# Routed experts in tiles of 128 slots, each expert's weights loaded and split once

## The chip, the cores and the metric

The kernel runs on one NeuronCore of one Trainium2 chip. The metric is the device time of one execution in microseconds, the median of some runs. TensorE (PE in the profile) multiplies, VectorE (DVE), ScalarE (ACT) and GpSimd (POOL) work on elements, SyncE (SP) issues DMAs. PEld is TensorE's weight load; a q behind an engine's name (PEldq, SPq) is its sequencer, the part that executes waits, register arithmetic, branches and the issue of instructions.

## The reference

Two blocks on an activation of 4 x 512 tokens with 512 channels, all in float32: a WKV scan and a mixture-of-experts FFN, then a cross attention and an FFN with emulated fp8. The change lies in the mixture of experts:

```python
shared = _swiglu(x, wg_s, wu_s, wd_s) * RATIO
affinity = jax.nn.sigmoid(jnp.einsum('bsh,eh->bse', x, centroids))
_, top_idx = jax.lax.top_k(affinity + gate_bias, 2)          # K = 2 of E = 16 experts
top_aff = jnp.take_along_axis(affinity, top_idx, axis=-1)
weights = top_aff / (top_aff.sum(-1, keepdims=True) + EPS)
mask = (jax.nn.one_hot(top_idx, E) * weights[..., None]).sum(-2)
for e in range(E):                                           # wg, wu: 512 x 256; wd: 256 x 512
    routed = routed + mask[..., e:e + 1] * _swiglu(x, wg[e], wu[e], wd[e])
```

with `_swiglu(x, wg, wu, wd) = silu(x @ wg) * (x @ wu) @ wd`. The 2048 tokens make 4096 (token, expert) pairs, and how many go to which expert is known only when the kernel runs.

## The kernel before

The kernel is a row of stages with a barrier of all engines between them. Every float32 operand of a matmul is split into two bf16 parts, high and low, and a product takes three matmuls (high x high, high x low, low x high).

`stage_kv` (long before the change's main part) also fills the DRAM tensor `slot_rows` with zeros, 31 DMAs of 256 rows on SP. `stage_route` normalises the tokens, computes the affinities, picks two experts for each token and gives each pair a slot: an expert's slots are consecutive and are padded to whole tiles of `SLOTS` = 256, so that 31 tiles always suffice. VectorE computes this in a chain of small dependent steps, at whose end `w_rows` holds, for each tile, the rows of `w_table` with its expert's weights. `stage_shared` computes the shared expert, and POOL scatters the tokens' rows into `slot_rows` (a row is 512 high and 512 low bf16 values).

`stage_routed` walks the 31 tiles, whether they are filled or not; an expert with several tiles has its weights loaded and split again for each. For tile i:

- SP loads the 256 slot rows (`xr`, 512 KB).
- POOL's `fetch` copies the tile's column of `w_rows` to `row` and issues an indirect DMA of the expert's 3072 float32 columns (1.5 MB) to `w_f` (double buffered).
- ACT's `weights` rounds them to bf16 in three pieces of 1024 columns (`w_hi`); POOL's `low` subtracts for the 2048 gate and up columns, DVE's `down_low` for the 1024 down columns (`w_lo`).
- PE's `transposes` turns the slot rows with 16 matmuls against an identity into PSUM (`pt`); ACT's `x_high` and DVE's `x_low` copy them out (`xT`).
- PE's `gate_up` makes the two 128-row halves f of gate and up: 48 matmuls of 256 columns in all. ACT's `silu`, DVE's `hidden`, ACT's `hidden_high` and DVE's `hidden_low` make the hidden activations and their two parts.
- PE's `down` makes the output rows, 12 matmuls of 512 columns; DVE's `copy_out` copies them to `y`, and ACT's `store` issues the DMA to `slot_out`.

The order on PE is written out by hand: `gate_up(i, f=0)`, `transposes(i + 1)`, `down(i - 1)`, `gate_up(i, f=1)`. `walk` is a hardware loop with two tiles in its body; the tile's number is a register there, and so are the values that the waits compare with. The addresses of the matmuls are constants. `stage_combine` then gathers each token's two output rows from `slot_out` and adds them, weighted, to the activation.

Of the kernel before, what the change touches and what calls it, by code (L numbers as in the profile page):

```python
# [5 lines left out]
F32 = mybir.dt.float32  # L6
# [526 lines left out]
SLOTS = 256  # L533
SUB = SLOTS // P
# [5 lines left out]
def stage_route(nc, X, xnT, rows, share, slot, w_rows, ident, centroids, gate_bias, ff_part, scales, inv_w, gu, dn,  # L540
# [7 lines left out]
    with ExitStack() as stack:  # L548
        m = Names(nc, stack, "route")
        wide = [P, NT, E_ROUTED]  # L550
        cent = m.sb("cent", [P, KC, E_ROUTED], F32)
# [8 lines left out]
        row_no = m.sb("row_no", [P, TILES_R], F32)  # L560
# [34 lines left out]
        with nc.Block() as block:  # L595
# [28 lines left out]
            def _(pool):  # L624
# [4 lines left out]
                pool.iota(row_no[:, :], [[0, TILES_R]], base=0, channel_multiplier=1,  # L629
# [16 lines left out]
            def _(dve):  # L646
# [84 lines left out]
                done.mark(dve.tensor_scalar(owner[:, :], owner[:, :], E_ROUTED - 1.0, float(P), ALU.min, ALU.mult))  # L731
                done.wait()
                done.mark(dve.tensor_tensor(owner[:, :], owner[:, :], row_no[:, :], ALU.add))
                done.wait()
                done.mark(dve.tensor_copy(w_rows[:, :], owner[:, :]))
# [193 lines left out]
def stage_routed(nc, slot_rows, slot_out, w_rows, w_table):  # L929
# [6 lines left out]
    assert TILES_R % 2 == 1  # L936
    with ExitStack() as stack:
        m = Names(nc, stack, "routed")
        w_f = [m.sb(f"w_f{j}", [P, W_ROW], F32) for j in range(2)]
        w = [[m.sb(f"w_{h}{j}", [P, W_ROW], BF16) for h in ("hi", "lo")] for j in range(2)]  # L940
        row = [m.sb(f"row{j}", [P, 1], U32) for j in range(2)]
        xr = [m.sb(f"xr{j}", [P, SUB, 2 * C], BF16) for j in range(2)]
        xT = [[m.sb(f"xT_{h}{j}", [P, KC, SLOTS], BF16) for h in ("hi", "lo")] for j in range(2)]
        act_g = [m.sb(f"act_g{f}", [P, SLOTS], F32) for f in range(FC)]
        hid = [m.sb(f"hid{f}", [P, SLOTS], F32) for f in range(FC)]
        hid_p = [[[m.sb(f"hid_{h}{f}{j}", [P, SLOTS], BF16) for h in ("hi", "lo")] for f in range(FC)]
                 for j in range(2)]
        y = [m.sb(f"y{j}", [P, SUB, C], F32) for j in range(2)]
        pt = [m.ps(f"pt_{h}", [P, KC, SLOTS], BF16) for h in ("hi", "lo")]
        pg = [m.ps(f"pg{f}", [P, 512], F32) for f in range(FC)]  # L950
        pu = [m.ps(f"pu{f}", [P, 512], F32) for f in range(FC)]
        py = [m.ps(f"py{s}", [P, C], F32) for s in range(SUB)]
        ident_bf = m.sb("ident", [P, P], BF16)

        made = m.sem("made")
        x_loaded = [m.sem(f"x_loaded{j}") for j in range(2)]
        w_loaded = [m.sem(f"w_loaded{j}") for j in range(2)]
        stored = [m.sem(f"stored{j}") for j in range(2)]
        t_ready = m.sem("t_ready")
        xt_hi = m.sem("xt_hi")  # L960
        xt_lo = m.sem("xt_lo")
        gu_hi = m.sem("gu_hi")
        gu_lo = m.sem("gu_lo")
        dn_hi = m.sem("dn_hi")
        dn_lo = m.sem("dn_lo")
        turn = m.sem("turn")
        row_ready = m.sem("row_ready")
# [9 lines left out]
        def walk(eng, first, last, turn_of):  # L977

            i = first
            if i % 2:  # L980
                turn_of(i, 1)
                i += 1
            with eng.Fori(0, (last + 1 - i) // 2) as m2:
                for j in range(2):
                    turn_of(2 * m2 + i + j, j)
            if (last + 1 - i) % 2:
                turn_of(last, last % 2)

        with nc.Block() as block:
            @block.sync  # L990
            def _(sp):
                def load(i, j):
                    sp.wait_ge(t_ready, i + 1)
                    sp.dma_start(xr[j][:, :, :], slot_rows[bass.ds(i * SLOTS, SLOTS), :]
                                 .rearrange("(s p) c -> p s c", p=P)).then_inc(x_loaded[j], 16)

                walk(sp, 0, TILES_R - 1, load)

            @block.tensor
            def _(pe):  # L1000
                pe.sem_inc(t_ready, LEAD)
                pe.sem_inc(pu_ready, 2 * FC)
                pe.sem_inc(y_ready, 2 * SUB)
                pe.wait_ge(made, 2)

                def transposes(i, j):
                    pe.wait_ge(x_loaded[j], 16 * ((i - j) // 2 + 1) if isinstance(i, int) else 8 * (i - j) + 16)
                    pe.wait_ge(xt_hi, i + LEAD)
                    pe.wait_ge(xt_lo, i + LEAD)
                    for h in range(2):  # L1010
                        for s in range(SUB):
                            for k in range(KC):
                                ins = pe.transpose(pt[h][:, k, s * P:(s + 1) * P],
                                                   xr[j][:, s, h * C + k * P:h * C + (k + 1) * P], ident_bf[:, :])
                    ins.then_inc(t_ready, 1)

                def gate_up(i, j, f):
                    if f == 0:
                        pe.wait_ge(gu_lo, i + 1)
                        pe.wait_ge(xt_hi, i + 1 + LEAD)  # L1020
                        pe.wait_ge(xt_lo, i + 1 + LEAD)
# [1437 lines left out]
```

## Time and profile before

| | us |
|---|---|
| time, median of 3 runs | 1838.59 (1835.06 to 1839.79) |
| the profiled execution | 1838.83, its span 1837.2 |
| PE busy | 1486.7 (81%) |
| DVE, ACT, POOL busy | 1356.6, 1066.1, 805.5 |
| routed stage, first to last matmul of its weights | 485.1 to 769.6 |
| mean granted TensorE clock of the span | 0.881 |

The span runs from the first to the last instruction. Busy shares are means over stages with different limits, so the routed stage is read by itself. A granted clock of 1.00 is TensorE's level of 2.4 GHz, 0.50 that of 1.2 GHz; a stretch between them has parts at either.

### The profile page before, as it was taken

The numbers are of one execution on the slowest core, as the hardware profiler recorded it, in microseconds if no ns is written. First come the engines' busy times: TensorE is split into PE (matmuls) and PEld (weight loads), VectorE is DVE, ScalarE is ACT, GpSimd is POOL, SyncE is SP. The second block draws the span as 40 slices with busy tenths as digits, with TensorE's granted clock in tenths as the row PEclk, the third lists the DMA queues.
The fourth block names the chain that finished last, engine by engine and source line by source line (L and its number), as shares of the span: only waits on it lengthen the run. The fifth ranks groups of instructions, "written<-read, shape, count | busy, mean of one in ns | idle before, by whom it ended". The sixth has DMA issues, their size and how long they took to land. (4 is left out here: it accounts for less than half of the span.)

```text
span 1837.2 us, 35647 instructions
## 1 busy us (share of the span) xinstructions
PE 1486.7 (81%) x9974; PEld 875.3 (48%) x9974; DVE 1356.6 (74%) x2341; ACT 1066.1 (58%) x1917; POOL 805.5 (44%) x637
## 2 busy tenths in 40 slices
PE   4768955799599999704899999999999998806766
PEld 2433435344477777502455555555555555403322
DVE  6996765788477777574488778877877777476698
ACT  3545655222355555304677777777777777344685
POOL 3773657610355555465655336534643543012000
PEclk9558965899799999955999999999999999957988
DMA  4107930642577777452265555555554555310111
GB/s 166 35 29 253 330 121 0 235 143 74 212 283 283 284 288 285 159 165 75 55 133 120 102 102 125 120 104 103 121 126 97 103 104 108 70 46 0 45 47 46
DMA packets 336618, 243.21 MB, mean 132 GB/s; under 512 B 277553, under 2 KB 289841, under 8 KB 330930
## 3 DMA queue, kind: packets, MB, share of 16 engines
q1 hardware_dynamic: 317394, 152.41, 32.7%
q0 software_dynamic: 10736, 73.93, 10.6%
q10 hardware_dynamic: 8432, 16.25, 2.3%
q8 instruction: 18, 0.29, 0.1%
q14 instruction: 38, 0.31, 0.1%
HBM read 121.96 MB, written 53.48 MB: 95 GB/s over the span
## 5 line engine op out<-in xcount | busy, mean ns | idle before, releaser
L1817 ACT ACTIVATE att_prob<-att_s,att_low 128x512 f32<-128x512 f32 x256 | 184.3, 720 | 166.6 <-DVE att_low L1882 165.8
L1891 DVE SCALAR_TENSOR_TENSOR att_p<-att_prob,att_inv,att_p 128x512 bf16<-128x512 f32 x256 | 230.2, 899 | 5.7 <-ACT att_p L1824 1.8
L1882 DVE CUSTOM_DVE_ANT_0 att_s<-att_bank_s,att_nmask 128x512 f32<-128x512 f32 x256 | 175.6, 686 | 58.0 <-PE att_bank_s L1720 55.7
L1734 PE MATMUL att_bank_o<-att_pT,att_V_hi 128*128 128x128 bf16 x2048 | 200.8, 220 | 2.5 <-DMA att_pT<-att_p 2.5
L1734 PEld LDWEIGHTS att_bank_o<-att_pT,att_V_hi 128*128 (+1 forms) x2048 | 168.7, 98 | 62.8 <-DMA att_pT<-att_p 3.9
L1971 POOL TENSOR_TENSOR att_q_lo<-att_qf,att_q_hi 128x512 bf16<-128x512 f32 x64 | 74.6, 1165 | 255.9 <-ACT att_q_hi L1811 255.8
L1734 PE MATMUL att_bank_o<-att_pT,att_V_lo 128*128 128x128 bf16 x1024 | 186.5, 220 | 0.0
L1824 ACT ACTIVATE att_p<-att_prob,att_inv 128x512 bf16<-128x512 f32 x256 | 181.0, 707 | 0.4 <-DVE att_inv L1887 0.4
L1214 POOL TENSOR_TENSOR routed_w_lo<-routed_w_f,routed_w_hi 128x2048 bf16<-128x2048 f32 x31 | 126.3, 4075 | 20.8 <-ACT routed_w_hi L1076 20.1
L1157 DVE TENSOR_TENSOR routed_hid_lo<-routed_hid,routed_hid_hi 128x256 bf16<-128x256 f32 x62 | 99.5, 1604 | 29.3 <-ACT routed_hid_hi L1098 28.7
L1699 PE MATMUL att_bank_q<-xnT_hi,att_wq_hi 128*128 (+1 forms) x256 | 99.0, 387 | 18.3 <-POOL att_wq_lo L2008 18.2
L1076 ACT ACTIVATE routed_w_hi<-routed_w_f 128x1024 bf16<-128x1024 f32 x93 | 97.4, 1050 | 24.3 <-DMA routed_w_f<-w_table,routed_row 13.8
L1720 PE MATMUL att_bank_s<-KT_hi,att_q_hi 128*128 (+1 forms) x256 | 97.6, 381 | 15.8 <-DVE att_low L1882 15.8
L1962 POOL TENSOR_TENSOR att_sq_f<-att_qf 128x512 f32<-128x512 f32 x64 | 68.6, 1072 | 85.3 <-PE att_bank_ss L1710 77.0
L1897 DVE TENSOR_TENSOR att_oT_lo<-att_bank_o,att_oT_hi 128x512 bf16<-128x512 f32 (+1 forms) x64 | 44.3, 692 | 78.0 <-ACT att_oT_hi L1830 78.0
L1734 PEld LDWEIGHTS att_bank_o<-att_pT,att_V_lo 128*128 (+1 forms) x1024 | 100.9, 99 | 0.0
L1748 PE MATMUL att_bank_y<-att_wo_hi,att_oT_hi 128*128 128x512 bf16 x256 | 97.6, 381 | 3.8 <-DVE X L1903 2.4
L1699 PE MATMUL att_bank_q<-xnT_hi,att_wq_lo 128*128 (+1 forms) x256 | 99.0, 387 | 0.0
L1699 PE MATMUL att_bank_q<-xnT_lo,att_wq_hi 128*128 (+1 forms) x256 | 99.0, 387 | 0.0
L1720 PE MATMUL att_bank_s<-KT_hi,att_q_lo 128*128 (+1 forms) x256 | 97.5, 381 | 0.0
L1720 PE MATMUL att_bank_s<-KT_lo,att_q_hi 128*128 (+1 forms) x256 | 97.3, 380 | 0.0
L1748 PE MATMUL att_bank_y<-att_wo_lo,att_oT_hi 128*128 128x512 bf16 x256 | 97.3, 380 | 0.0
(314 smaller groups left out, 4282.9 us busy)
## 6 DMA issues: line engine op xcount, KB each, us to landing
slot_rows<-kv_zeros SPq DMA_DIRECT2D x31, 512.0 KB, 6.1
routed_xr<-slot_rows SPq DMA_DIRECT2D x31, 512.0 KB, 3.9
slot_out<-routed_y ACTq DMA_DIRECT2D x31, 512.0 KB, 2.8
ff<-w_ff SPq DMA_DIRECT2D x16, 512.0 KB, 4.7
shared_ff<-w_ff SPq DMA_DIRECT2D x32, 256.0 KB, 3.9
X<-x SPq DMA_DIRECT2D x4, 1024.0 KB, 9.1
wkv_v<-ctx_t SPq DMA_DIRECT2D x16, 256.0 KB, 2.6
w_ff<-shared_ff SPq DMA_DIRECT2D x32, 128.0 KB, 1.7
```

The lines of the kernel that those rows point to most:

```text
L1076: ins = act.activation(w[j][0][:, at], w_f[j][:, at], ACT.Copy)
L1157: dve.tensor_tensor(hid_p[j][f][1][:, :], hid[f][:, :], hid_p[j][f][0][:, :], ALU.subtract).then_inc(lo_ready, 1)
L1214: pool.tensor_tensor(w[j][1][:, 0:GU], w_f[j][:, 0:GU], w[j][0][:, 0:GU], ALU.subtract).then_inc(gu_lo, 1)
L1699: ins = pe.matmul(bank_q[h % 2][:, :], wq[a][:, g % 2 * KC + k, h * HD:(h + 1) * HD], xnT[c][:, k, bass.ds(b * S, S)], start=(k == 0 and a ...
L1720: ins = pe.matmul(bank_s[N % 2][:, :], q[a][:, h, i * P:(i + 1) * P], KT[c][:, it // B, bass.ds(it % B * S, S)], start=(a + c == 0), stop= ...
L1734: ins = pe.matmul(bank_o[h % 2][:, i * P:(i + 1) * P], V[a][:, it % 2 * TPB + k, :], pT[N % SLOTS_P][:, c * TPB + k, :], start=(k == 0 and ...
L1748: ins = pe.matmul(bank_y[:, :], oT[a][:, o_slot(it, h), i * P:(i + 1) * P], wo[c][:, h, :], start=(h == 0 and a + c == 0), stop=(h == GROU ...
L1817: act.activation(prob[N % SLOTS_P][:, :], s[N % SLOTS_S][:, :], ACT.Exp, scale=-1.0, bias=low[:, N:N + 1], accum_out=total[:, N:N + 1]).th ...
L1824: act.activation(p[N % SLOTS_P][:, 0, :], prob[N % SLOTS_P][:, :], ACT.Copy, scale=inv[:, N:N + 1]).then_inc(p_hi, 1)
L1882: dve.tensor_tensor_reduce(s[N % SLOTS_S][:, :], bank_s[N % 2][:, :], nmask[:, N % TPB, :], 1.0, 3.0e38, ALU.add, ALU.min, low[:, N:N + 1] ...
L1891: dve.scalar_tensor_tensor(p[N % SLOTS_P][:, 1, :], prob[N % SLOTS_P][:, :], inv[:, N:N + 1], p[N % SLOTS_P][:, 0, :], ALU.mult, ALU.subtr ...
L1971: pool.tensor_tensor(q[1][:, h, :], qf[h][:, :], q[0][:, h, :], ALU.subtract).then_inc(q_lo, 1)
```

## The change

Tiles have 128 slots, and there are 47 of them. `stage_route` computes four tables instead of `w_rows`: for each tile the number of its run (`tile_run`; a run is one expert that has any tile) and the place of its weights (`tile_at`), for each run its expert's row (`run_row`) and the end of its tiles (`run_end`). Each engine reads a table entry into a register with `value_load`. `stage_routed` keeps the split weights of four runs (`w`, four slots of 3072 columns in the high and the low tensor). POOL loads and splits all 16 runs' weights once each (run 0 is split by ACT and DVE), and waits for a slot's tiles to be done before it writes the slot again. The slot rows are no longer transposed by PE: `dma_start_transpose` on SP brings them from DRAM already transposed, four tiles deep. PE's `gate_up` makes a tile's 48 matmuls of 128 columns, `down` 6 of 512 columns; gate and up each fill one PSUM tile for both halves. The weights' addresses are now register values plus constants. ACT copies the output rows and stores them. Loops have four tiles in their body. The zero fill has 47 DMAs of 128 rows.

```diff
-SLOTS = 256
-SUB = SLOTS // P
+SLOTS = P
+RUN_SLOTS = 4
...
+                done.mark(dve.tensor_scalar(any_tile[:, :], tiles[:, :], 1.0, None, ALU.min))
+                done.wait()
+                done.mark(dve.tensor_tensor(passed[:, :, :], passed[:, :, :], any_tile[:, :].unsqueeze(1)
+                                            .to_broadcast([P, TILES_R, E_ROUTED]), ALU.mult))
+                done.mark(dve.tensor_tensor_scan(runs_end[:, :], one_row[:, :], any_tile[:, :], 0.0, ALU.mult, ALU.add))
+                done.wait()
                 done.mark(dve.tensor_reduce(owner[:, :], passed[:, :, :], AX.X, ALU.add))
...
+                done.mark(dve.tensor_scalar(plan["tile_at"][:, :], owner[:, :], float(W_ROW), None, ALU.mult))
+                done.mark(dve.tensor_copy(plan["run_end"][:, :], run_f[1][:, :]))
...
+    DEEP = 4
+        w = [m.sb(f"w_{h}", [P, RUN_SLOTS * W_ROW], BF16) for h in ("hi", "lo")]
+        xT = [m.sb(f"xT{j}", [P, 2 * KC, SLOTS], BF16) for j in range(DEEP)]
...
                 def load(i, j):
+                    sp.wait_ge(pu_ready, i + 1)
+                    sp.sem_inc(sp_turn, 1)
+                    sp.dma_start_transpose(xT[j][:, :, :], slot_rows[bass.ds(i * SLOTS, SLOTS), :]
+                                           ).then_inc(x_loaded[j], 16)
...
+                def gate_up(i, j):
+                    run = pe.value_load(tile_run[0:1, bass.ds(i, 1)], min_val=0, max_val=E_ROUTED - 1)
+                    at = pe.value_load(tile_at[0:1, bass.ds(i, 1)], min_val=0, max_val=(RUN_SLOTS - 1) * W_ROW)
+                    pe.wait_ge(x_loaded[j], 4 * (i - j) + 16)
+                    pe.wait_ge(gu_ready, run + 1)
+                    for which, bank, ready, free in ((0, pg, pg_ready, g_ready), (1, pu, pu_ready, hid_ready)):
+                        pe.wait_ge(free, i + 1)
+                        for f in range(FC):
                             for k in range(KC):
+                                col = k * 2 * F_EXP + which * F_EXP + f * P
+                                for a, b in ((0, 0), (0, 1), (1, 0)):
+                                    ins = pe.matmul(bank[j % 2][:, f * SLOTS:(f + 1) * SLOTS],
+                                                    w[a][:, bass.ds(at + col, P)], xT[j][:, b * KC + k, :],
+                                                    start=(k == 0 and a + b == 0), stop=(k == KC - 1 and a == 1))
                         ins.then_inc(ready, 1)
                 def down(i, j):
+                    run = pe.value_load(tile_run[0:1, bass.ds(i, 1)], min_val=0, max_val=E_ROUTED - 1)
+                    at = pe.value_load(tile_at[0:1, bass.ds(i, 1)], min_val=0, max_val=(RUN_SLOTS - 1) * W_ROW)
+                    pe.wait_ge(dn_ready, run + 1)
+                    pe.wait_ge(lo_ready, i + 1)
+                    pe.wait_ge(y_copied, i + 1)
                     for f in range(FC):
+                        for a, b in ((0, 0), (0, 1), (1, 0)):
+                            ins = pe.matmul(py[j % 2][:, :], hid_p[j][a][:, f * SLOTS:(f + 1) * SLOTS],
+                                            w[b][:, bass.ds(at + GU + f * C, C)], start=(f == 0 and a + b == 0),
+                                            stop=(f == FC - 1 and a == 1))
+                    ins.then_inc(y_ready, 1)
                 def turn_of(i, j):
+                    gate_up(i, j)
+                    down(i - LEAD, (j - LEAD) % DEEP)
...
+                def turn_of(i, j):
+                    silu(i, j)
+                    hidden_high(i, j)
+                    copy_out(i - LEAD, (j - LEAD) % DEEP)
...
+                def fetch(run):
+                    row = pool.value_load(run_row[0:1, run:run + 1], min_val=0, max_val=(E_ROUTED - 1) * P)
+                    pool.dma_start(w_f[run % 2][:, :], w_table[bass.ds(row, P), :]).then_inc(w_loaded[run % 2], 16)
+                def split(run):
+                    gu_at, dn_at = place(run)
+                    pool.wait_ge(w_loaded[run % 2], 16 * (run // 2 + 1))
+                    if run >= RUN_SLOTS:
+                        end = pool.value_load(run_end[0:1, run - RUN_SLOTS:run - RUN_SLOTS + 1],
+                                              min_val=0, max_val=TILES_R)
+                        pool.wait_ge(y_ready, end + DEEP)
+                    pool.sem_inc(pool_turn, 1)
+                    pool.tensor_copy(w[0][:, gu_at], w_f[run % 2][:, 0:GU]).then_inc(gu_hi, 1)
+                    pool.wait_ge(gu_hi, run + 1)
+                    pool.tensor_tensor(w[1][:, gu_at], w_f[run % 2][:, 0:GU], w[0][:, gu_at], ALU.subtract
+                                       ).then_inc(gu_ready, 1)
+                    pool.tensor_copy(w[0][:, dn_at], w_f[run % 2][:, GU:]).then_inc(dn_hi, 1)
+                    pool.wait_ge(dn_hi, run + 1)
+                    pool.tensor_tensor(w[1][:, dn_at], w_f[run % 2][:, GU:], w[0][:, dn_at], ALU.subtract
+                                       ).then_inc(dn_ready, 1)
...
-    Z_TILES = 2
+    Z_TILES = 1
-    Z_STEP = 8
+    Z_STEP = 12
```

## Rows read from the trace of the kernel before

**Rows 1.** Busy time by stretch: start of the routed stage, its matmuls. Columns: PE, PEld, DVE, ACT, POOL (instructions), granted clock, DMA share, GB/s.

```profile
466.00:485.00 19.00, 1.86 (x16) 1.62 (x16) 4.85 (x2) 7.14 (x7) 7.07 (x8) 0.59 0.65 249
485.00:770.00 285.00, 276.59 (x2340) 207.62 (x2340) 214.52 (x246) 154.77 (x242) 156.42 (x87) 0.99 0.69 267
```

**Rows 2.** Waits inside the routed stage, 510 to 760 us: total, times, longest.

```profile
POOL routed_row L1205 <- DVE routed_w_lo L1162: 74.1, 26, 2.9
PE routed_pg L1027 <- POOL routed_w_lo L1214: 7.2, 15, 0.8
```

**Rows 3.** Timeline of the routed stage: its first piece of weights, first and last matmul.

```profile
476.98 2.95 ACT L1076 ACTIVATE routed_w_hi<-routed_w_f 128x1024 bf16<-128x1024 f32 x3 [9.65 <-DMA routed_w_f<-w_table,routed_row]
...
485.06 0.37 PE L1027 MATMUL routed_pg<-routed_xT_hi,routed_w_hi 128*128 128x256 bf16 x1 [12.47 <-DVE routed_xT_lo L1147]
...
769.26 0.38 PE L1040 MATMUL routed_py<-routed_w_hi,routed_hid_lo 128*128 128x512 bf16 x1
```

**Rows 4.** Timeline of PE at granted clock 1.00: 256, 128 (eight merged) and 512 columns.

```profile
600.30 0.27 PE L1027 MATMUL routed_pg<-routed_xT_lo,routed_w_hi 128*128 128x256 bf16 x1
...
600.41 0.27 PE L1027 MATMUL routed_pg<-routed_xT_hi,routed_w_lo 128*128 128x256 bf16 x1
...
606.11 0.61 PE L1013 MATMUL routed_pt_hi<-routed_ident,routed_xr 128*128 128x128 bf16 x8
...
606.55 0.61 PE L1013 MATMUL routed_pt_lo<-routed_ident,routed_xr 128*128 128x128 bf16 x8
...
607.00 0.38 PE L1040 MATMUL routed_py<-routed_w_hi,routed_hid_hi 128*128 128x512 bf16 x1
...
607.22 0.38 PE L1040 MATMUL routed_py<-routed_w_lo,routed_hid_hi 128*128 128x512 bf16 x1
```

**Rows 5.** L1734 of the attention on PE's sequencer, 925.5 to 927.1: count, ns min/median/max, first and last start.

```profile
L1734 PEldq FUSED_REGOPS  x4: 55/58/120, 925.9 to 926.7; - x4
L1734 PEldq ALU_OP  x4: 32/32/32, 926.1 to 926.9; - x4
```

**Rows 6.** PE's sequencer in the routed stage, same columns: loop branch, a wait, register arithmetic.

```profile
L983 PEldq COMPARE_BRANCH  x8: 215/215/215, 610.4 to 738.6; - x8
...
L1021 PEldq EVENT_SEMAPHORE  x31: 51/51/51, 484.8 to 757.0; - x31
...
L1023 PEldq FUSED_REGOPS  x28: 37/44/51, 501.1 to 749.9; - x28
```

**Rows 7.** A one-element copy (ns as above); one of the smallest DMAs, its us to landing.

```profile
L1205 POOL COPY routed_row<-w_rows x31: 181/182/195, 466.7 to 743.4; 128x1 uint32 x28, 128x1 uint32<-128x1 uint32 x3
...
kv_bk<-bk_cols SPq DMA_DIRECT2D x1, 2.0 KB, 1.6
```

**Rows 8.** POOL's conversions and subtractions elsewhere in the kernel, by source line, ns.

```profile
L1940 POOL CAST att_wq_hi<-att_w_f x3: 1890/1894/1898, 972.7 to 1325.8; 128x2048 f32 x3
...
L643 POOL TENSOR_TENSOR gu_lo<-route_gu_f,gu_hi x2: 4044/4044/4045, 314.6 to 320.7; 128x2048 bf16<-128x2048 f32 x2
L643 POOL TENSOR_TENSOR dn_lo<-route_dn_f,dn_hi x2: 2108/2110/2112, 318.6 to 324.7; 128x1024 bf16<-128x1024 f32 x2
```

**Rows 9.** Timeline of DVE at the end of the route stage.

```profile
327.96 0.74 DVE L721 TENSOR_REDUCE route_slot_f<-route_picked 128x16 f32<-128x256 f32 x2
...
328.90 0.67 DVE L726 TENSOR_TENSOR route_passed<-route_tile_no,route_tiles_end 128x496 f32<-128x496 f32 x1
...
330.31 0.18 DVE L731 TENSOR_SCALAR route_owner<-route_owner 128x31 f32<-128x31 f32 x1
```

**Rows 10.** The attention's DMA transposes of 128 x 1024 bf16, 1402 to 1441: issue ns; that stretch.

```profile
L1674 SPq DMA_TRANSPOSE att_pT<-att_p x16: 1232/1233/1297, 1401.2 to 1440.6; - x16
...
1402.00:1441.00 39.00, 39.00 (x307) 22.79 (x305) 28.83 (x67) 30.53 (x63) 14.93 (x15) 1.00 0.53 101
```

**Rows 11.** Timeline of PE at granted clock 0.50, 256 columns.

```profile
485.23 0.42 PE L1027 MATMUL routed_pg<-routed_xT_lo,routed_w_hi 128*128 128x256 bf16 x1
...
485.44 0.42 PE L1027 MATMUL routed_pg<-routed_xT_hi,routed_w_lo 128*128 128x256 bf16 x1
```

More of the change, by code:

```diff
@@ L979, in walk, with place @@
             i = first
-            if i % 2:
-                turn_of(i, 1)
+            while i % DEEP:
+                turn_of(i, i % DEEP)
                 i += 1
[L983 to L987, printed above, removed]
+            loops = (last + 1 - i) // DEEP
+            with eng.Fori(0, loops) as q:
+                for j in range(DEEP):
+                    turn_of(DEEP * q + i + j, j)
+            for t in range(i + DEEP * loops, last + 1):
+                turn_of(t, t % DEEP)
+        def place(run):
+            return slice(run % RUN_SLOTS * W_ROW, run % RUN_SLOTS * W_ROW + GU), \
+                slice(run % RUN_SLOTS * W_ROW + GU, (run % RUN_SLOTS + 1) * W_ROW)
         with nc.Block() as block:
@@ L1017, in gate_up @@
[L1017 to L1021, printed above, removed]
-                    for which, bank, ready, free in ((0, pg, pg_ready, g_ready), (1, pu, pu_ready, hid_ready)):
-                        pe.wait_ge(free, FC * i + f + 1)
-                        for k in range(KC):
-                            at = k * 2 * F_EXP + which * F_EXP + f * P
-                            for a, b in ((0, 0), (0, 1), (1, 0)):
-                                ins = pe.matmul(bank[f][:, 0:SLOTS], w[j][a][:, at:at + P], xT[j][b][:, k, :],
-                                                start=(k == 0 and a + b == 0), stop=(k == KC - 1 and a == 1))
+                pe.sem_inc(pu_ready, DEEP)
@@ L1062, in _ @@
+                    ins.then_inc(y_ready, 1)
+                def turn_of(i, j):
+                    gate_up(i, j)
+                    down(i - LEAD, (j - LEAD) % DEEP)
+                for i in range(LEAD):
+                    gate_up(i, i)
+                walk(pe, LEAD, TILES_R - 1, turn_of)
+                for i in range(TILES_R - LEAD, TILES_R):
+                    down(i, i % DEEP)
             @block.scalar
@@ L1197, in _ @@
+                walk(dve, 0, TILES_R - 1, turn_of)
             @block.gpsimd
             def _(pool):
[L1199 to L1210 removed]
@@ L1231, in stage_combine @@
+                fetch(0)
+                fetch(1)
+                pool.wait_ge(gu_ready, 1)
+                pool.wait_ge(dn_ready, 1)
+                fetch(2)
+                for run in range(1, E_ROUTED):
+                    split(run)
+                    if run + 2 < E_ROUTED:
+                        pool.wait_ge(gu_ready, run + 1)
+                        pool.wait_ge(dn_ready, run + 1)
+                        fetch(run + 2)
 def stage_combine(nc, X, share, slot, slot_out, stats):
```

312 lines of the change are left out of this document (99 added, 213 removed).

## The prediction

> **What bounds the kernel now.** I read the busy shares by stretch first, because the change touches one stage and a little on either side. In the routed stage PE is busy 276.6 of 285 us at granted clock 0.99, its 2.4 GHz level; DVE, ACT and POOL are busy 215, 155 and 156 us, the DMA queues 0.69 of the time [rows 1]. The waits inside the stage agree: POOL waits 74 us for others, PE only 7.2 us for POOL [rows 2]. So TensorE sets the pace, from its first weight matmul at 485.06 to its last at 769.26 + 0.38 = 769.64, that is 284.6 us for 31 tiles, 9.18 us each [rows 3]. The timeline of PE says what a tile is made of: a matmul of 256 columns each 0.11 us, one of 128 each 0.055 us (eight transposes in 0.44 us), one of 512 each 0.215 us [rows 4]. 48 x 0.11 + 16 x 0.055 + 12 x 0.215 = 8.7 us; the other 0.4 us are the slow start and the loop's ends.
>
> **How many tiles are full.** The reference's inputs, put through its router, give the 16 experts 832, 1, 845, 0, 1, 0, 1140, 0, 2, 15, 47, 10, 341, 40, 207 and 615 pairs. With 128 slots that is 13 runs of 7, 1, 7, 1, 9, 1, 1, 1, 1, 3, 1, 2 and 5 tiles, 40 of the 47; the last 7 repeat the last run. All 47 are computed.
>
> **TensorE's array.** A tile after has 48 matmuls of 128 columns and 6 of 512: 48 x 0.055 + 6 x 0.215 = 3.9 us, for 47 tiles 185 us. If nothing else paced PE, the stage would lose nearly 100 us. So the question is what feeds PE.
>
> **PE's sequencer.** In `gate_up` each step of k has three matmuls with three weight loads from two register addresses (high and low), one piece of register arithmetic for each. The attention's line L1734 has exactly that form: after a stall, with PE's queue empty, four such steps start 0.8 us apart from first to last, 0.27 us a step; both rows say so and both are rounded to 0.1 us, so I take 0.26 [rows 5]. The array needs 3 x 0.055 = 0.165 us for it. There the deficit is filled up by the 512-column matmuls between; here 16 steps follow one another. Before, a step had constant addresses and 0.33 us of array time, so issue was covered. Per tile after:
> - `gate_up`: 16 x 0.26 = 4.2 us; `down`: two steps of the same form, 0.5 us (its array time, 1.3 us, is longer, but the queue is short of work elsewhere).
> - seven waits with a register's value, each about 0.05 us of wait and 0.05 of arithmetic [rows 6]: 0.7 us.
> - a loop branch of 0.22 us and its 0.08 us of arithmetic per four tiles: 0.07 us; addresses of the table entries, 4 x 0.044: 0.2 us [rows 6].
> - four `value_load`, L each.
>
> That is 5.6 us + 4 L a tile. It is serial work on one sequencer, the same in each tile, so a queue behind it can't buffer it away: at 5.6 against 3.9 us the array is starved already at L = 0.
>
> **The load of a register.** No row shows one. Below, it can't be cheaper than a wait, 0.05 us, which the sequencer does by itself [rows 6]. Above, a DMA of 2 KB lands 1.6 us after its issue [rows 7]: a round trip to memory with descriptors, more than a register load is. Between them the nearest row is POOL's copy of one element per partition, 0.18 us, a read and a write of SBUF by an engine made for it [rows 7]. That a sequencer's read of SBUF costs more than that, and less than the DMA, is an assumption; I take the geometric mean of the two rows, 0.54 us. Nothing in the code lets a load run ahead: the next instructions need its value, and PE's own queue is empty. Pace: 5.6 + 4 x 0.54 = 7.8 us a tile, 47 x 7.8 = 366 us. Bounds: 5.8 us (274 us) and 12.0 us (565 us).
>
> The Trainium skill, DMA: Bandwidth & Descriptors, section Latency and other measured facts, gives a floor of about 600 ns for a `tensor_load`. With 0.6 us the pace would be 8.0 us and the total 1936; no row here shows it.
>
> **POOL.** A run costs a conversion of 2048 columns 1.9 us, of 1024 half that, subtractions 4.04 and 2.11 us [rows 8], together 9.0 us, and with issue, gaps and two loads about 11.5 us. 15 runs, 173 us, lie beside 366. Runs 1 to 7 are ready long before their tiles. Run 8 may only start when run 4's last tile (24) is done, and runs 8 to 12 serve tiles 28, 29, 32, 33 and 35. At 7.8 us a tile, run 8 comes in time (6.5 us for its first half, tile 28 is a tile away), run 9 about 3 us late, the rest in time: +3 us. At paces under 6 us this chain decides: 27 tiles, then 4.5 runs of 11.5 us, then 12 tiles, 39 p + 52 us.
>
> **Transposes by DMA.** The attention's are of the same size, 128 x 1024 bf16: 1.23 us of issue on SP, and one every 2.5 us keeps the queues 0.53 busy, 1.3 us each [rows 10]. 47 of them are 61 us of queue time, where 15 of 31 loads of 1.5 MB go away. Covered by a pace of 7.8 us and four tiles of depth.
>
> **The edges.** Start: before, ACT's first piece at 476.98 and PE at 485.06, 8.1 us apart through POOL's 4.06 and DVE's copy [rows 3]. After, ACT rounds 2048 columns (2 us) and DVE subtracts them (about 2 us), no transposes: 3.8 us, so -4.3 us. Route: VectorE's chain ends the stage. The old end (0.67 + 0.67 + 3 x 0.18) is 1.9 us; the new one has three operations on 752 columns (1.0 us each, by width from 0.67 for 496), seven on 256 (0.38, as L721 0.37) and some eleven small ones (0.17): 3.0 + 2.7 + 1.9 = 7.6, so +5.7 us [rows 9]. The zero fill has as many bytes per issue and fewer in all, on a queue that is waiting for the values: 0. Combine: 0.
>
> **Sum**, against the profiled execution's 1838.8 (the median is 1838.6): 1838.8 - 284.6 + 366 + 3 - 4.3 + 5.7 = 1924.6, say 1924 us, 4.7% slower. With the bounds of L: 1834 and 2124.
>
> **Rivals.**
> - *The array paces, not the sequencer.* If issue and loads run ahead in PE's queue, the pace is 3.9 us and POOL's chain decides: 39 x 3.9 + 52 = 204, total 1760. The point from which it decides is a pace under 5.9 us. For it: transposes in the routed stage run at 0.055 us in 16s [rows 4]. Against it: each 16 follow 24 slower matmuls, in which the sequencer can get ahead; after a stall it is 0.26 a step [rows 5]. The Trainium skill, TensorE: Matmul & The Clock Gate, section Back-to-back issue gap, names about 81 ns for a matmul of 128 columns in a stream of load and matmul pairs; with that as the whole cost the pace would be 5.2 us and the total 1811. The measured spacings lie on both sides of it, 0.055 us [rows 4] and 0.26 / 3 = 0.087 us [rows 5].
> - *Cheap loads*, L up to 0.15 us: 1834 to 1851; at the lower end within 0.3% of no change.
> - *Dear loads*, L from 1.05 to 1.6 us: 2020 to 2124.
> - *The granted clock falls*, because the starved array is busy half the time. In 466 to 485, with PE busy a tenth, it was 0.59 [rows 1]; at the 1.2 GHz level 256 columns took 0.21 us [rows 11], so a tile would need 7.7 us of array time. That hides behind a pace of 7.8 only in part; I price it at 1 us a tile, 1971. Against it: the matmuls come in long rows, not in bursts with long gaps.
> - *Transposes from DRAM take longer than a tile*: 47 x t from t = 7.8 us on, at 10 us 2030. The sixfold of the 1.3 us in rows 10 would be needed.
>
> **Chances.** Forecast (L 0.15 to 1.05) 0.60; dear loads 0.12; half clock 0.05; slow transposes 0.03; cheap loads 0.07, of which 0.04 within 0.3%; array paces 0.13. Slower by over 0.3%: 0.83; within: 0.04; faster: 0.13. 0.3% is about what a measurement of this kernel can tell from no change. Range: from the lowest bound of L, 1834 us, to L = 1.26 us, 2060 us, which takes in the cheap loads, the half clock, the slow transposes and nearly half of the dear loads; left out are the array case, 0.13, and the rest of the dear loads, 0.07.
>
> **What would show it.** Right: `PEldq` rows for the loads, four per tile; steps of k about 0.26 us apart; first to last routed matmul near 366 us; PE idle ended by "issue", not by POOL or DMA; POOL idle for long in the first 24 tiles. Wrong: matmuls 0.055 us apart throughout a tile, PE waiting for POOL at tiles 28 to 35, x loads as what PE waits for, or loads in a row that overlap.

## The result, and the profile after

The kernel after takes 1921.38 us (median of 4 runs, 1920.68 to 1921.74), the kernel before 1838.14 us beside it (4 runs, 1835.06 to 1839.79): ratio 1.0458, 95% interval 1.0444 to 1.0473. The prediction was 1924 us, between 1834 and 2060. Spans of the profiled executions: 1837.2 us before, 1920.0 us after.

Where the 82.8 us lie is read from the timeline: the first matmul with weights, and the last.

```profile
484.37 0.39 PE L1052 MATMUL routed_pg<-routed_xT,routed_w_hi 128*128 128x128 bf16 x2 [15.05 <-DVE routed_w_lo L1131]
...
601.72 0.22 PE L1052 MATMUL routed_pu<-routed_xT,routed_w_lo 128*128 128x128 bf16 x1
603.33 0.54 PE L1065 MATMUL routed_py<-routed_w_hi,routed_hid_hi 128*128 x1 [1.39 <-issue]
...
604.94 0.63 PE L1065 MATMUL routed_py<-routed_w_lo,routed_hid_hi 128*128 x1
605.37 0.63 PE L1065 MATMUL routed_py<-routed_w_hi,routed_hid_lo 128*128 x1
...
853.15 0.38 PE L1065 MATMUL routed_py<-routed_w_hi,routed_hid_lo 128*128 x1
```

The stage starts 0.7 us earlier than before [rows 3] and lasts 369.2 us in place of 284.6, 7.85 us for each of 47 tiles in place of 9.18 for each of 31: +84.6 us. What follows it is 1.1 us shorter. -0.7 + 84.6 - 1.1 = 82.8 us. The 0.7 us hide two larger terms: the route stage ends 5.3 us later (331.0 before, 336.3 after), and the way from its end to the first weight matmul is 6.0 us shorter (154.1 and 148.1 us).

Busy times of the stage and of what comes ahead of it (columns as in [rows 1]), and the waits inside the stage, 490 to 850 us (columns as in [rows 2]):

```profile
466.00:485.00 19.00, 3.74 (x21) 1.72 (x20) 6.20 (x7) 4.14 (x3) 1.16 (x2) 0.70 0.66 208
485.00:855.00 370.00, 264.88 (x2534) 173.72 (x2532) 66.86 (x95) 65.63 (x141) 145.71 (x74) 0.96 0.42 124
```

```profile
DVE routed_hid L1138 <- PE routed_pu L1052: 265.0, 46, 6.9
POOL routed_w_hi L1159 <- PE routed_py L1065: 129.5, 5, 55.8
...
PEld routed_py L1065 <- issue: 85.3, 78, 2.0
PEld routed_pg L1052 <- issue: 54.8, 51, 2.4
PE routed_py L1065 <- issue: 43.5, 30, 1.8
PE routed_pg L1052 <- issue: 30.1, 35, 1.4
DVE routed_hid_lo L1140 <- ACT routed_hid_hi L1100: 27.7, 47, 0.6
PE routed_py L1065 <- DVE routed_hid_lo L1140: 22.9, 14, 1.7
```

Every engine is idle more than before and each waits for TensorE; DVE is busy 67 us of 370 where it was busy 215 of 285 [rows 1]. Pool waits 56 us ahead of run 8, whose slot is free only when run 4's tiles are done. What TensorE waits for is "issue", time in which the profile names no other engine and no DMA: twice a tile a gap such as the 1.39 us ahead of 603.33. The 22.9 us that the profile puts down to `hid_lo` are 14 such gaps, of 1.5 to 1.7 us: `down` needs the `hid_lo` of the tile two before, which was done a tile earlier, and the profile names a later one that ended inside the gap. Of the gaps put down to Pool, 3.1 and 3.1 us, only one is longer than its neighbours:

```profile
709.79 0.28 PE L1052 MATMUL routed_pg<-routed_xT,routed_w_hi 128*128 128x128 bf16 x2 [1.91 <-POOL routed_w_lo L1161]
```

There the sequencer stood still for about 1.2 us, between L1045's row at 708.3 us and L1047's at 709.6, for run 9; nowhere else in the stage did it pause for more than a quarter of a microsecond.

Note how a busy share can mislead: matmuls that come 0.08 us apart with a modelled length of 0.22 us overlap, so PE still counts as busy for 265 us of 370, while the array needs 47 x 3.9 = 185.

What fills the gaps is seen when PE's sequencer is looked at by source line. The two lines of `gate_up` that load `run` and `at`, the two of `down`, and the k-steps of one tile at 605.9 us (count, ns min/median/max, first and last start):

```profile
L1042 PEldq FUSED_REGOPS  x77: 42/151/168, 472.0 to 841.0; - x77
L1042 PEldq TENSOR_LOAD <-tile_run x47: 297/305/491, 471.4 to 840.7; - x47
L1042 PEldq SEQ_ASSERT  x47: 18/18/28, 472.2 to 841.2; - x47
L1043 PEldq TENSOR_LOAD <-tile_at x47: 294/302/318, 472.3 to 841.3; - x47
...
L1058 PEldq TENSOR_LOAD <-tile_run x47: 297/303/313, 499.4 to 850.2; - x47
...
L1059 PEldq TENSOR_LOAD <-tile_at x47: 293/302/564, 500.0 to 850.9; - x47
...
L1052 PEldq FUSED_REGOPS  x16: 46/46/51, 605.9 to 609.6; - x16
```

Four loads a tile as foreseen. A load is 0.30 us, and the test of its bounds is another 0.15 us of arithmetic and 0.02 of assertion; with the pauses between them it is 0.65 us from the start of a load to the next instruction. Sixteen k-steps start within 3.7 us, 0.24 to 0.25 us each, where the array needs 0.165 us.

### The profile page after: what moved, and what is told of

It reads as the page before. It is cut to its first block and busy times, and to the rows that moved or that the text cites. A ratio compares the mean times of both kernels' runs of the same rounds, so it can differ in the third digit from the quotient of the medians.

```text
span 1920.0 us, 37789 instructions
## 1 busy us (share of the span) xinstructions
PE 1477.6 (77%) x10156; PEld 840.7 (44%) x10157; DVE 1214.1 (63%) x2206; ACT 974.2 (51%) x1812; POOL 786.3 (41%) x618
## 3 DMA queue, kind: packets, MB, share of 16 engines
q1 hardware_dynamic: 356930, 144.55, 31.8%
## 5 line engine op out<-in xcount | busy, mean ns | idle before, releaser
L1138 DVE TENSOR_TENSOR routed_hid<-routed_act_g,routed_pu 128x256 f32<-128x256 f32 x47 | 19.8, 422 | 268.4 <-PE routed_pu L1052 268.4
L1052 PE MATMUL routed_pg<-routed_xT,routed_w_hi 128*128 128x128 bf16 x752 | 94.1, 232 | 48.3 <-issue 30.1
L1698 PE MATMUL att_bank_y<-att_wo_hi,att_oT_lo 128*128 128x512 bf16 x256 | 97.4, 380 | 0.0
```

Source lines behind the costliest of these rows:

```text
L1052: ins = pe.matmul(bank[j % 2][:, f * SLOTS:(f + 1) * SLOTS], w[a][:, bass.ds(at + col, P)], xT[j][:, b * KC + k, :], start=(k == 0 and a + ...
L1698: ins = pe.matmul(bank_y[:, :], oT[a][:, o_slot(it, h), i * P:(i + 1) * P], wo[c][:, h, :], start=(h == 0 and a + c == 0), stop=(h == GROU ...
```

## The experiments

Theory A is the prediction's: TensorE's sequencer sets the pace, because its loads and address arithmetic are serial. Theory B: the array, its clock or its data set it. Theory C: Pool's splitting does. Ratios are to the kernel before, with 95% intervals.

### e1: no test of bounds on the address

```
-  at = pe.value_load(tile_at[0:1, bass.ds(i, 1)], min_val=0, max_val=(RUN_SLOTS - 1) * W_ROW)
+  at = nc.s_assert_within(pe.value_load(tile_at[0:1, bass.ds(i, 1)]), 0, (RUN_SLOTS - 1) * W_ROW,
+                          skip_runtime_bounds_check_because="the tables hold it")
```

> The kernel after, but the two loads of the weight address on TensorE's queue (gate_up's and down's) without the test of their bounds; nothing else differs. Theory A, that TensorE's sequencer paces the routed stage because its loads and address arithmetic stand in series with the work: the trace of after has 151 ns for the test, 18 ns for the assertion behind it and some 0.1 us of gaps around them, so 0.25 us twice a tile, 47 x 0.5 = 24 us less: about 1897 us. Theory B, that the array, its clock or the data it waits for pace the stage and the sequencer runs ahead: no change, 1921 us within 3. Theory C, that the splitting of the weights by Pool paces it: no change either, 1921 us.

Measured: 1894.68 us, ratio 1.0309 (1.0292 to 1.0326). 26.7 us less than after, 26.7 / 94 = 0.28 us for one test, as theory A has it (1897 us) and neither of the others.

### e2: two loads a tile

```
-  at = pe.value_load(tile_at[...], ...)
+  at = (run % RUN_SLOTS) * W_ROW
```

> The kernel after, with two loads a tile in place of four: TensorE works the address out of the run's number that it has loaded, (run mod 4) x 5120 or so, instead of loading it from the table. Theory A: a load with its test takes 0.65 us from its start to the start of what follows, so 47 x 2 x 0.65 = 61 us less, and two or three register instructions of about 0.05 us come back, 47 x 2 x 0.12 = 11 us: about 1871 us. Theories B and C: 1921 us within 3.

Measured: 1863.12 us, ratio 1.0135 (1.0118 to 1.0151). 58.3 us less, 0.62 us for a load, net of the arithmetic that took its place. I had expected 50 us; the remainder and the product turned out nearly free: the first register work of `down` takes 0.12 us in place of 0.05, and the work for the second table entry is gone.

### e3: six loads a tile

```
+  _ = pe.value_load(tile_run[0:1, bass.ds(i, 1)], min_val=0, max_val=E_ROUTED - 1)   # in gate_up and in down
```

> The kernel after, with two loads a tile more (the run's number is read twice, the first reading goes unused). Theory A: 47 x 2 x 0.65 = 61 us more, about 1982 us. Theories B and C: what is ahead of the array or hidden costs nothing until it fills its cover; 1921 to 1930 us.

Measured: 1979.38 us, ratio 1.0776 (1.0758 to 1.0794). 58.0 us more, 0.62 us a load again. With 2, 4 and 6 loads the time is a straight line: 1863, 1921, 1979. Between 2 and 6 loads no part of a load hides behind anything. Theories B and C are out for the kernel after.

### e4: no loads, address from a register

```
+  ws = [m.sb(f"ws_{h}", [P, W_ROW + P], BF16) for h in ("hi", "lo")]      # the first run's weights, written once
+  at = pe.value_load(tile_at[0:1, 0:1], min_val=0, max_val=P)             # ahead of the loop
-  run = ...; at = ...; pe.wait_ge(gu_ready, run + 1); pe.wait_ge(dn_ready, run + 1)
-  w[a][:, bass.ds(at + col, P)]
+  ws[a][:, bass.ds(at + col, P)]
```

> The kernel after, but every tile is multiplied by the first run's weights, which are copied once to a buffer that nothing rewrites; the address comes from one register loaded ahead of the loop, and TensorE waits for no run's weights (so the other experts' weights are left out of the result; Pool still loads and splits them all). Theory A: four loads of 0.65 us a tile are gone and the register arithmetic of the k-steps stays: 47 x 2.6 = 122 us less, about 1799 us, 5.2 us a tile. Theory B: no change. Theory C: the waits for the splitting are gone and the stage falls to the array's 3.9 us a tile, 184 us in place of 369: about 1736 us, or what Pool's own 15 runs of 11.5 us leave, 1745 us.

Measured: 1750.20 us, ratio 0.9520 (0.9504 to 0.9536); the stage lasts 188.6 us, 4.01 us a tile. That is 49 us below what I expected of theory A, and within 5 us of the 1745 us that I had written down for theory C. The trace says why: with `at` the same in every tile the compiled loop had no address arithmetic left. The experiment took away both of theory A's costs, not one, and the waits for Pool's splits with them, so by itself it can't tell A from C; e1 to e3 do. Pool is the next limit here: it splits until 683.3 us, 7.5 us beyond TensorE's last matmul, and the next stage has to wait for it. The run does show that a matmul whose address stands in a register is not slower by itself, and that array and clock allow 4.0 us a tile.

### e5: arithmetic, no loads

```
+  at = 2 * i      # in gate_up and in down; ws, and the waits left out, as in e4
```

> As the run with registers and no loads (every tile is multiplied by the first run's weights, taken here from an offset of 2i elements, so what is multiplied is not the experts' weights), but the offset changes with the tile, so that the compiled loop works out two addresses for each three matmuls again, as after does. The run before it fell to 1750 us, below the 1799 us that the loads alone explain, and its loop had no address arithmetic left. Theory A1, loads and arithmetic both stand in series: 16 k-steps of 0.24 us, 0.5 for down, 0.35 for the waits left and 0.1 for the loop make 4.8 to 5.2 us a tile, 47 x 5.0 = 235 us against the 189 us just measured: about 1796 us (1787 to 1806). Theory A2, the loads alone cost and the arithmetic runs ahead of the array: 1750 us.

Measured: 1775.14 us, ratio 0.9664 (0.9647 to 0.9680), 12 us below the range of A1 and 25 us above e4 and A2; the stage lasts 219.7 us, 4.67 us a tile. The timeline of PE shows two halves of tiles, the first with matmuls that start as they are issued, the second with matmuls that were issued earlier than the array could take them:

```profile
559.95 0.28 PE L1052 MATMUL routed_pu<-routed_xT,routed_ws_hi 128*128 128x128 bf16 x2
560.11 0.22 PE L1052 MATMUL routed_pu<-routed_xT,routed_ws_lo 128*128 128x128 bf16 x1
560.23 0.28 PE L1052 MATMUL routed_pu<-routed_xT,routed_ws_hi 128*128 128x128 bf16 x2
...
563.48 0.27 PE L1052 MATMUL routed_pg<-routed_xT,routed_ws_hi 128*128 128x128 bf16 x2
563.59 0.22 PE L1052 MATMUL routed_pg<-routed_xT,routed_ws_lo 128*128 128x128 bf16 x1
563.65 0.28 PE L1052 MATMUL routed_pg<-routed_xT,routed_ws_hi 128*128 128x128 bf16 x2
```

In the first a step is 0.24 us, the sequencer's pace. In the second, behind the six long matmuls of `down`, it is 0.17 us, the array's: while `down` ran, the sequencer got ahead. The sequencer itself did not change its pace. The 16 steps of the second tile on the sequencer, and the branch that closes a round of four tiles (columns as in [rows 5]):

```profile
L1052 PEldq FUSED_REGOPS  x16: 46/46/46, 562.6 to 566.3; - x16
...
L1017 PEldq COMPARE_BRANCH  x10: 76/208/221, 519.2 to 690.4; - x10
```

16 steps start within 3.7 us, as in after, and the two of `down` take 0.5 us from 562.0. The branches are 19.0 us apart: 4.75 us a tile. In these 40 tiles the sequencer is never idle, and the array's 4.0 us hide behind it. The other seven tiles are written out ahead of the loop and behind it, with offsets that are constants; the trace has no address arithmetic for them, and once the start is over they take 4.0 us as in e4. So the mean is 4.67. What the arithmetic costs is the difference of the two turns, 0.77 us a tile in the loop, not its own length. This is A1's mechanism; its 4.8 to 5.2 us a tile were a little too dear, and it had all 47 tiles at that pace. Splitting the 7.85 us of after: 4.75 for a tile of this run's loop, 4 x 0.62 = 2.48 for the loads, and by difference 0.62 for the two waits against a register's value and the addresses of the table entries, which this run leaves out.

### e6: the kernel before, with DMA transposes

```
-  transposes(i + 1, 1 - j); x_high(i + 1, 1 - j); x_low(i + 1, 1 - j)
-  sp.dma_start(xr[j][:, :, :], slot_rows[...])
+  sp.dma_start_transpose(xT[j][:, :, :], slot_rows[bass.ds(i * SLOTS, SLOTS), :])
```

> The kernel before with one part of the change alone: a tile's 256 slot rows are transposed by the DMA, TensorE's 16 transposes a tile and the two copies out of PSUM are gone. Theory A, which has the stage of before bound by the array: 16 x 0.055 = 0.9 us a tile, 31 x 0.9 = 27 us less, about 1811 us. Rival, that what paces the kernel before is the chain of ScalarE, VectorE and the weights: under 5 us less, 1833 to 1838 us. Rival, that a DMA transpose of 256 rows lands late or holds up the weights' transfers of 1.5 MB a tile: 1845 us or more.

Measured: 1840.07 us (10 runs, 1836.51 to 1842.30), ratio 1.0009 (1.0000 to 1.0019); from first to last weight matmul 284.6 us, as before to the tenth. Theory A's 27 us did not come; the time lies just above the first rival's range and below the second's. A stretch of it, then the same stretch of before (columns as in [rows 1]):

```profile
580.00:670.00 90.00, 80.22 (x594) 56.52 (x595) 65.90 (x70) 41.37 (x69) 51.62 (x29) 1.00 0.94 286
```

```profile
580.00:670.00 90.00, 87.03 (x740) 65.38 (x739) 70.94 (x78) 49.98 (x79) 51.80 (x29) 1.00 0.74 286
```

TensorE has 7 us less to do in 90 and idles them. Its waits in 490 to 730 us:

```profile
PEld routed_py L1020 <- DVE routed_hid_lo L1119: 20.7, 26, 1.7
PE routed_pg L1007 <- POOL routed_w_lo L1168: 18.2, 25, 1.0
...
PE routed_py L1020 <- DVE routed_hid_lo L1119: 7.0, 11, 1.2
```

And the queue that SP issues on, in 490 to 730 us, first of e6, then of before (packets, MB, share of the 16 DMA engines):

```profile
q1 hardware_dynamic: 54080, 13.63, 31.8%
```

```profile
q1 hardware_dynamic: 7340, 14.15, 17.9%
```

So taking work off the array of the kernel before gives nothing by itself: something else ends at the same pace. The candidates are the splitting of 1.5 MB of weights for each tile, and the transfers, since the transposed load holds the DMA engines 1.8 times as long for the same bytes. One round of Pool's, with what VectorE does in it:

```profile
598.81 4.07 POOL L1168 TENSOR_TENSOR routed_w_lo<-routed_w_f,routed_w_hi 128x2048 bf16<-128x2048 f32 x1 [0.28 <-ACT routed_w_hi L1052]
600.19 2.97 DVE L1119 TENSOR_TENSOR routed_hid_lo<-routed_hid,routed_hid_hi 128x256 bf16<-128x256 f32 x1 [0.56 <-ACT routed_hid_hi L1069]
603.09 1.28 DVE L1131 COPY routed_y<-routed_py 128x512 f32<-128x512 f32 x2
604.28 1.21 DVE L1124 TENSOR_TENSOR routed_w_lo<-routed_w_f,routed_w_hi 128x1024 bf16<-128x1024 f32 x1
605.73 0.18 POOL L1159 COPY routed_row<-w_rows 128x1 uint32 x1 [2.85 <-DVE routed_w_lo L1124]
606.72 0.97 POOL L1162 DMA_INDIRECT routed_w_f<-w_table,routed_row  x1 [0.81 <-POOL routed_row L1159]
608.22 4.07 POOL L1168 TENSOR_TENSOR routed_w_lo<-routed_w_f,routed_w_hi 128x2048 bf16<-128x2048 f32 x1 [0.52 <-ACT routed_w_hi L1052]
```

Pool subtracts, waits for VectorE's `w_lo`, issues the next fetch and subtracts again: 4.07 + 2.85 + 0.18 + 0.81 + 0.97 + 0.52 = 9.4 us. Only in the last 0.5 us, where ScalarE's rounding comes late, can TensorE or a transfer have a part in this round. VectorE's `hid_lo`, 0.42 us elsewhere, ends 0.3 us after Pool's subtraction does, and its `w_lo` stands behind it. Over the stage Pool's round is 9.2 us in e6 and in before alike, which is the pace of both. So the trace points to the splitting chain; no run changes that chain alone, so this is read from the trace and not tested.

### e10 and e11: half of the weights' bytes

```
+  n = P if isinstance(i, int) and i < 2 else P // 2
-  pool.indirect_dma_start(w_f[j][:, :], None, w_table, IndirectOffsetOnAxis(ap=row[j][:, :], axis=0))
+  pool.indirect_dma_start(w_f[j][0:n, :], None, w_table, IndirectOffsetOnAxis(ap=row[j][0:n, :], axis=0))
```

> The kernel before with DMA transposes, which gained nothing, and from the third tile on with the weights of half the partitions loaded (the other half keeps the first two tiles' weights, so the result is not the reference's). Theory D, that the transfers took what TensorE gave up (the DMA engines' share was 0.94 there against 0.71 before, and the weights are loaded once a tile): their share falls below 0.8 and the stage falls to the array's 7.9 us and the 0.3 us of its waits, 31 x 8.2 = 254 us against 284.6: about 1810 us. Theory E, that the chain of splitting (ScalarE, then Pool and VectorE, then the next fetch) paces it at 9.18 us a tile: under 6 us less, 1834 to 1840 us.

> The kernel before, from the third tile on with the weights of half the partitions loaded (the result is not the reference's). Before's TensorE is busy 0.97 of the stage: the array paces it and the transfers are hidden, so no more than 3 us less: 1835 to 1838 us. If the transfers were its second bound as well: 1825 us or less.

Measured: e10 1831.40 us, ratio 0.9964 (0.9951 to 0.9976); e11 1844.88 us, ratio 1.0045 (1.0028 to 1.0062). e10 gave back 8 us of the 30 expected, between the two theories' ranges: its stage is 276.3 us, the DMA engines' share 0.80, and TensorE still waits 19.6 us for Pool's `w_lo` in 260. In 490 to 730 us ScalarE's waits for the weights' transfers fell from 6.8 us in e6 to 2.2, and Pool's for ScalarE from 7.5 to 0.2; Pool's round became 8.9 us. That leans to the splitting chain, with a smaller part, about what came back, for the transfers. The probe was poor, though: half of the partitions is not half of the transfer. In e11 the weights' queue held 35.5% of the DMA engines for 21 MB in 260 us, against 40.3% for 40 MB in 240 us before, and the kernel became 8.3 us slower than before measured beside it (1836.60 us), outside both ranges that I had named, with ScalarE waiting 13.3 us for weights; why, was not found. How the lost 27 us divide between chain and transfers stays open.

### e7 and e8: tiles of 256 slots on the structure of after

```
-SLOTS = P
+SLOTS = 2 * P            # 31 tiles; py and y hold two halves, down's six matmuls are done for each
 at = (run % RUN_SLOTS) * W_ROW     # e8 only
```

> The kernel after with tiles of 256 slots in place of 128 (31 tiles; four loads a tile as after). Theory A: the sequencer's turn stays what it is, 2.6 us of loads, 3.9 of k-steps, 0.9 of down, 0.8 of waits and loop, 8.2 us, and the array now needs 48 x 0.11 + 12 x 0.215 = 7.9 us: they are about level, 8.3 us a tile, 31 x 8.3 = 257 us against 369: about 1812 us (1800 to 1825). If the loads were in series with the array instead of with the sequencer's own work (the queue empties at each load), 7.9 + 2.6 = 10.5 us a tile, 326 us: 1881 us. If Pool's splitting paces: no change, 1921 us.

> Tiles of 256 slots and two loads a tile, the address worked out of the run's number. Theory A: the sequencer needs 8.2 - 1.3 + 0.2 = 7.1 us a tile and the array's 7.9 us pace the stage: 31 x 7.95 = 246 us, about 1801 us, faster than before by 37 us. If the loads empty the array's queue: 7.9 + 1.3 = 9.2 us a tile, 285 us, 1840 us.

Measured: e7 1813.76 us, ratio 0.9873 (0.9856 to 0.9889), stage 257.7 us; e8 1804.92 us, ratio 0.9828 (0.9811 to 0.9844), stage 252.1 us, 8.13 us a tile. The stage of e8 (columns as in [rows 1]):

```profile
485.00:735.00 250.00, 245.04 (x1852) 182.62 (x1851) 63.88 (x62) 68.75 (x92) 150.01 (x74) 0.99 0.75 209
```

Both times are theory A's. Two loads fewer are worth 5.6 us of stage here in 31 tiles, 0.18 us a tile where they were 1.24: a step of 0.33 us of array time covers 0.24 us of arithmetic, and the lead that it builds up covers the loads. The loads don't empty the array's queue as long as the array is the slower of the two. The same weights-once, table-driven scheme is 5.6% faster with tiles twice as large.

### e9: weights as the moving operand

```
-  48 matmuls pg/pu <- w[a][:, bass.ds(at + col, P)] (stationary), xT[j][:, b * KC + k, :] (128 columns)
+  for k in range(KC):
+      for a, b in ((0, 0), (0, 1), (1, 0)):
+          pe.matmul(pgu[j % 2][:, :], xT[j][:, b * KC + k, :], w[a][:, bass.ds(at + k * 2 * F_EXP, 2 * F_EXP)], ...)
+  four transposes of hid_p into PSUM, one VectorE copy out of it to hid_T, which down reads
+  at = (run % RUN_SLOTS) * W_ROW
```

> Tiles of 128 slots, two loads a tile, and gate and up worked out the other way round: the slots are the stationary operand and the weights the moving one of 512 columns, 12 matmuls and 8 addresses a tile in place of 48 and 32; TensorE then transposes the hidden values (4 of 128 columns) and VectorE copies them out of PSUM. Theory A: the sequencer needs 1.3 us of loads, 0.3 of address work behind them, 1.0 for 4 k-steps, 0.5 for down, 0.8 for waits and loop, about 3.9 us a tile; the array 18 x 0.215 + 4 x 0.055 = 4.1 us; Pool's chain of 39 p + 52 us gives 212 us at 4.1. So 212 to 230 us of stage against 369: 1764 to 1782 us, about 1772. If the loads empty the array's queue: 4.1 + 1.3 + 0.3 = 5.7 us a tile, 268 us, 1820 us.

Measured: 1794.46 us, ratio 0.9768 (0.9751 to 0.9784), 127 us faster than after with the same 47 tiles, but 12 us above the top of what I expected. Where Pool is quiet, up to 564 us, one tile follows another in 4.1 us; the whole stage is 242.9 us, 5.17 a tile. Two candidates are in its waits (485 to 725 us): Pool waits for a slot and hands its splits over late, and TensorE's transposes wait for VectorE's `hid_lo`:

```profile
POOL routed_w_hi L1182 <- PE routed_py L1076: 43.9, 3, 22.9
...
PEld routed_pt L1051 <- DVE routed_hid_lo L1161: 15.4, 10, 2.4
PE routed_pgu L1063 <- POOL routed_w_lo L1184: 13.8, 3, 7.1
PE routed_pt L1051 <- DVE routed_hid_lo L1161: 10.9, 8, 1.9
```

### e12: eight slots for the split weights

The edit is to the kernel of e9:

```
-RUN_SLOTS = 4
+RUN_SLOTS = 8            # hid_p, hid_T and y with two buffers each, to make room
```

> The swapped kernel with eight slots for split weights in place of four (two buffers in place of four for the hidden values and the outputs make the room), so that Pool waits for the tiles of eight runs back instead of four. Theory P, that the 243 us of its stage, against 47 x 4.2 = 197 us for tiles that wait for nothing (560 to 600 us of its trace), are Pool's stalls handed on: three waits of Pool for TensorE of 44 us in all, after which TensorE waits for the splits. Eight slots take them away: Pool's 15 runs of 11.5 us are 173 us and end ahead of the tiles; the stage falls to 200 to 215 us and the kernel to 1751 to 1766 us. Theory Q, that the tiles in which Pool works are themselves slower (VectorE's subtraction takes 0.42 us while Pool is idle and up to 4.3 us while Pool works): Pool still works 173 us of the stage, about a third of the loss or less comes back, 1780 to 1794 us.

Measured: 1780.78 us, ratio 0.9693 (0.9677 to 0.9709), the fastest of all that compute everything; the stage is 227.9 us. 15 of the 49 us over 47 x 4.12 = 194 came back (the 4.2 us that I had expected from was too high), a third, as theory Q has it, and the total lies at the lower edge of its range; theory P's range, up to 1766 us, was missed. TensorE no longer waits for `w_lo`, but its weight loads still wait 17.0 us for `hid_lo`. How the other 34 us divide between that and the granted clock, 0.89 to 0.96 in the stretches up to 600 us, was not measured; nor was what the fewer buffers cost. The timeline shows the mechanism of Q, Pool's and VectorE's instructions side by side:

```profile
533.61 4.07 POOL L1186 TENSOR_TENSOR routed_w_lo<-routed_w_f,routed_w_hi 128x2048 bf16<-128x2048 f32 x1
533.95 4.01 DVE L1163 TENSOR_TENSOR routed_hid_lo<-routed_hid,routed_hid_hi 128x256 bf16<-128x256 f32 x1 [0.59 <-ACT routed_hid_hi L1115]
537.62 1.23 POOL L1188 CAST routed_w_hi<-routed_w_f 128x1024 bf16<-128x1024 f32 x1
538.01 0.11 PEld L1052 LDWEIGHTS routed_pt<-routed_ident,routed_hid_hi 128*128 128x128 bf16 x2 [2.16 <-DVE routed_hid_lo L1163]
```

A subtraction of 256 columns takes 4.01 us and ends at 537.96, 0.3 us after Pool's. The same line over 520 to 600 us, with Pool at work, and over 655 to 712 us, with Pool nearly done:

```profile
L1163 DVE TENSOR_TENSOR routed_hid_lo<-routed_hid,routed_hid_hi x15: 426/1550/4253, 523.9 to 597.0; 128x256 bf16<-128x256 f32 x15
```

```profile
L1163 DVE TENSOR_TENSOR routed_hid_lo<-routed_hid,routed_hid_hi x13: 424/426/2459, 656.2 to 707.2; 128x256 bf16<-128x256 f32 x13
```

## Why the prediction was right, by its own steps

- **The sequencer paces the stage: right, and shown.** e1, e2 and e3 each moved the time by their loads and tests, within 8 us of what theory A expected; e5 over e4 is the part of the arithmetic that the array does not cover.
- **Steps of k at 0.26 us: 0.24 to 0.25.** The form in [rows 5] was the right one to read, rounded up.
- **5.6 us without the loads: 7.85 - 4 x 0.62 = 5.37.** The smaller step makes most of the difference. That `down`'s 0.5 us counts in full, though its array time is longer, was right: e5's sequencer rows have it too. It counts wherever the sequencer is the slower of the two over a whole tile.
- **L, taken as 0.54 us: 0.62.** The geometric mean of two far rows, Pool's copy of 0.18 us and a DMA of 1.6, came within 15%, which is luck as much as method. What I had not seen is that a load is two costs, 0.30 us of reading and about as much for the test of bounds (0.28 in e1). The Trainium skill, DMA: Bandwidth & Descriptors, section Latency and other measured facts, has 600 ns; the load alone is half of that here, and with its test the runs agree with it.
- **366 + 3 us of stage: 369.2.** Terms too dear by 0.23 us a tile and loads too cheap by 0.32 nearly cancel: 47 x 0.09 = 4 us. Rounding 7.76 up to 7.8 covered 2 of them, and the 3 us set aside for Pool the rest: the wait for its splits, which is in the 7.85, was about 1.2 us (ahead of 709.79), for run 9 as foreseen. The exact agreement is such a cancelling, not precision.
- **The chain of Pool, 39 p + 52 us:** hidden in after as foreseen. At e9's pace, 4.1 us, it gives 212 us; the stage was 243. Its run of 11.5 us was right (531.62 to 542.88 in e12, 11.3 us). The sum left out that Pool at work slows VectorE; with e12's eight slots, which free the chain, 34 us over the array's pace remained.
- **Edges.** Route +5.7 predicted, +5.3 measured. Start -4.3 predicted, -6.0 measured. Combine and the rest 0, measured -1.1.
- **Transposes hidden: right.** TensorE never waits for x in after; the DMA engines are 0.42 busy.
- **The clock.** The granted clock was 0.96 in the stage, 0.99 before: some stretches fell to the 1.2 GHz level, such as the one from 604.94 to 605.37 above, where 512 columns took 0.43 us, twice the 0.215 of [rows 4]. With six loads, TensorE starved further, it was 0.83 over 485 to 675 us, and a load still cost 0.62 us. The slower array hid behind the sequencer.
- **The array paces (rival): wrong for after**, but e4 shows where it would have ended: 188.6 us of stage.
- **What bounds the kernel before.** The prediction said that TensorE alone sets its pace. That was not needed for the sum, and it was too simple: e6 took 0.9 us a tile from TensorE and gained nothing, and of Pool's round in e6's trace at most the last 0.5 us waits for TensorE's work or a transfer.

## What to carry to other kernels

An operand address that is looked up in the loop costs sequencer time in series: count the sequencer's turn (loads, tests, address arithmetic, register waits) against the array's turn for the same matmuls, and make the matmuls long enough, 256 or 512 columns, that the array's is the longer. Work an address out of a value already loaded instead of loading it too, and take care that what is kept for Pool to do lies beside VectorE work that can wait. Halving the tile to skip padding halves exactly the cover that such addresses need.

## What the runs showed of the hardware that I had not expected

- A load into TensorE's sequencer is 0.30 us, its test of bounds 0.28 us more with its gaps; loads in a row never overlapped (2, 4 and 6 of them: 1863, 1921 and 1979 us).
- VectorE's subtraction of 256 columns, SBUF to SBUF, takes 0.42 us alone and up to 4.3 us beside Pool; the one at 533.95 us ends 0.3 us after Pool's. In the kernel before it is there too (`hid_lo`, 0.42 to 3.2 us), with little effect (TensorE's weight loads wait 0.6 us for it in 240); in e6 they wait 20.7 us for it in 240. The Trainium skill, SBUF — State Buffer, section SBUF: two separate sides, says that the port pair shared by GpSimd and VectorE is an exclusive lock, also for a VectorE instruction with two SBUF inputs against a GpSimd one that reads SBUF. The trace agrees.
- A DMA transpose from DRAM held the DMA engines 1.8 times as long as the plain load of the same rows (31.8% for 13.6 MB against 17.9% for 14.2 MB), beside busier queues; with half of the weights' bytes (e10, e11) it was 27.6% for 15.2 MB against 18.8% for 14.7 MB, 1.4 times a byte. The Trainium skill, Advanced Engine Details and Errata, section X-Bar Transpose (TRN2), has transposing DMAs as fast as regular ones; here the measurement decides.
- Asking for half of the partitions did not halve a gather's hold on the DMA engines (e11).
